# A two-layer graph network on one core: shares turned three turns behind the scores, products four behind

## The edit

Three distances are moved by one turn. Transposing the shares goes from two to three turns behind the scores, and the products with the values, and with them the merges, from three to four. The factor buffers grow from four to eight, and the waits that are counted in turns follow. The gather's code has no edited line, but its second wait is written with `BEHIND` and its first is for the products of the group that had the buffer before.

```diff
-        TURNED, BEHIND, OUT = 2, 3, 16
+        TURNED, BEHIND, OUT = 3, 4, 16
...
-        fac = [s.sb(f"fac{i}", [P, CH]) for i in range(4)]
+        fac = [s.sb(f"fac{i}", [P, CH]) for i in range(U)]
...
-                    act(fac[j % 4][:, :], fall[j % 2][:, :], ACT.Exp).then_inc(fac_done, 1)
+                    act(fac[j][:, :], fall[j % 2][:, :], ACT.Exp).then_inc(fac_done, 1)
...
-                    if j % 2 == 0 and past(u, 3):
+                    if j % 2 == 0 and past(u, 4):
                         held["stores"] = nc.values_load_multi_w_load_instructions(
-                            t.need0[0:1, bass.ds(u * CH - 3 * CH, 2, CH)], engines=[mybir.EngineType.Activation],
+                            t.need0[0:1, bass.ds(u * CH - BEHIND * CH, 2, CH)], engines=[mybir.EngineType.Activation],
...
-                        if isinstance(u, int) and u >= GN - 2:
-                            eng.wait_ge(last_free, u - GN + 3)
+                        if isinstance(u, int) and u > GN - BEHIND:
+                            eng.wait_ge(last_free, u - GN + BEHIND)
                         else:
-                            eng.wait_ge(fac_done, u + 3)
+                            eng.wait_ge(fac_done, u + BEHIND)
```

More of the change, by code:

```diff
@@ L1154, in _ @@
                 final = nc.values_load_multi_w_load_instructions(
-                    t.need0[0:1, bass.ds(GN * CH - 3 * CH, 2, CH)], engines=[mybir.EngineType.Activation],
+                    t.need0[0:1, bass.ds(GN * CH - BEHIND * CH, BEHIND - 1, CH)], engines=[mybir.EngineType.Activation],
                     min_val=1, max_val=16 * NQ + 1, skip_runtime_bounds_check_because=why)[1]
-                for n in range(2):
+                for n in range(BEHIND - 1):
                     eng.wait_ge(stored, final[n])
@@ L1218, in merge @@
                         eng.wait_ge(acc_done, i)
-                    v.scalar_tensor_tensor(acc[:, o, :], acc[:, (o - 1) % ACCS, :], fac[j % 4][:, c:c + 1],
+                    v.scalar_tensor_tensor(acc[:, o, :], acc[:, (o - 1) % ACCS, :], fac[j][:, c:c + 1],
                                            p_o[c // 2][:, VE * (c % 2):VE * (c % 2) + VE], ALU.mult, ALU.add
```

## The program it belongs to

```python
Q, K, V = ((enh @ W + b).reshape(N, H, D) for W, b in ...)      # H = 4 heads, D = 64
mod_k = K[src] + 0.2 * rel_w[edge_relations][:, None, :]
scores = jnp.einsum('ehd,ehd->eh', Q[dst], mod_k) / D ** 0.5
seg_max = jax.ops.segment_max(scores, dst, num_segments=N)
ex = jnp.exp(scores - seg_max[dst])
denom = jax.ops.segment_sum(ex, dst, num_segments=N)
agg = jax.ops.segment_sum((ex / denom[dst])[:, :, None] * V[src], dst, num_segments=N)
```

## Baseline

| what | value |
|---|---|
| time, median of 3 (lowest to highest) | 5311.19 us (5310.01 to 5316.54) |
| span of the profiled execution | 6485.7 us |
| TensorE matmul busy | 5220.5 us, 80% |
| VectorE busy | 4026.9 us, 62% |
| GpSimd busy | 3450.1 us, 53% |
| ScalarE busy | 2464.8 us, 38% |
| moved by DMA | 1012.12 MB, 156 GB/s |

### Profiler output for the unedited kernel

How to read it: one execution, slowest core, us unless ns; L and a number is a source line. 1 busy time by engine, 2 the same in 40 slices (tenths; PEclk the granted TensorE clock), 3 DMA queues, 4 the chain that set the end, 5 groups by cost and what they waited for, 6 DMA issues and landing times. The chain is left out here.

```text
span 6485.7 us, 135713 instructions
## 1 busy us (share of the span) xinstructions
PE 5220.5 (80%) x35890; PEld 3523.2 (54%) x35891; DVE 4026.9 (62%) x12083; ACT 2464.8 (38%) x9191; POOL 3450.1 (53%) x3692
## 2 busy tenths in 40 slices
PE   5567777777777777787789578888888988888888
PEld 3345555555555555555545245555555555555555
DVE  4546666666666666666677356666666666666663
ACT  3333444444444444444422023333343433343334
POOL 3355555555555555555534465555555555555550
PEclk8879888999899999999989789999999999999998
DMA  4467666666666666666556444444444444444341
GB/s 142 135 181 212 186 190 188 192 190 189 190 189 191 190 190 191 188 190 185 176 173 219 129 135 121 127 125 127 124 129 125 131 122 124 124 127 124 115 125 32
DMA packets 530784, 1012.12 MB, mean 156 GB/s; under 512 B 78704, under 2 KB 316228, under 8 KB 530482
## 3 DMA queue, kind: packets, MB, share of 16 engines
q0 software_dynamic: 222064, 682.28, 36.7%
q1 hardware_dynamic: 183208, 177.93, 8.7%
q10 hardware_dynamic: 125274, 149.65, 7.6%
HBM read 877.62 MB, written 135.15 MB: 156 GB/s over the span
## 5 line engine op out<-in xcount | busy, mean ns | idle before, releaser
L932 POOL DMA_INDIRECT at_kv<-kv_rows,at_idx x1760 | 1674.8, 952 | 1236.3 <-remote 493.0
L1912 POOL DMA_INDIRECT rm_xg<-tx_rows,rm_src x1568 | 1489.3, 950 | 1172.1 <-PE rm_pa L1959 551.8
L1959 PE MATMUL rm_pa<-rm_xg,rm_oh 128*126 x3750 | 1116.5, 417 | 236.4 <-issue 105.0
L2325 DVE SCALAR_TENSOR_TENSOR rm_acc<-rm_acc,rm_kp,rm_pa 126x256 f32<-126x256 f32 x1875 | 897.3, 479 | 474.1 <-PE rm_pa L1959 161.7
L1959 PEld LDWEIGHTS rm_pa<-rm_xg,rm_oh 128*126 128x126 f32 x3750 | 659.6, 197 | 600.4 <-issue 509.5
L1123 ACT ACTIVATE at_ex<-at_p_s,at_ntop 128x128 f32<-128x128 f32 x1760 | 501.4, 367 | 1049.3 <-DVE at_ntop L1201 723.1
L1064 PE MATMUL at_p_o<-at_kv,at_pt 128*64 128x129 f32 x7040 | 602.4, 288 | 227.7 <-issue 196.4
L1029 PE MATMUL at_p_k<-g_ident,at_kv 128*128 128x128 f32 x3520 | 549.5, 302 | 210.0 <-issue 119.5
L1219 DVE SCALAR_TENSOR_TENSOR at_acc<-at_acc,at_fac,at_p_o 128x129 f32<-128x129 f32 x1760 | 612.7, 348 | 155.7 <-remote 82.6
L1193 DVE TENSOR_REDUCE at_cmax<-at_p_s 128x4 f32<-128x512 f32 x440 | 301.1, 684 | 602.9 <-DMA pre_rows_i<-pad_edge_type,pre_edge_i 572.2
L2133 ACT ACTIVATE rm_pr<-rm_psc,rm_ntop 126x126 f32<-126x126 f32 x1200 | 421.7, 364 | 628.1 <-DVE rm_ntop L2352 411.8
(11 more groups left out here) (315 smaller groups left out, 6969.0 us busy)
## 6 DMA issues: line engine op xcount, KB each, us to landing
at_row<-rows ACTq DMA_DIRECT2D x220, 256.0 KB
agg_rows<-rm_acc SPq DMA_DIRECT2D x300, 126.0 KB
rm_st<-agg_rows ACTq DMA_DIRECT2D x75, 504.0 KB
rm_srow<-agg_rows ACTq DMA_DIRECT2D x75, 504.0 KB
tx_rows<-up_tx SPq DMA_DIRECT2D x49, 768.0 KB, 3.6
at_kv<-kv_rows,at_idx POOLq DMA_INDIRECT x1760
rm_xg<-tx_rows,rm_src POOLq DMA_INDIRECT x1568
sums<-at_acc SPq DMA_DIRECT2D x196, 64.5 KB
```

The lines of the kernel that those rows point to most:

```text
L932: eng.indirect_dma_start(out=kv[j][:, c, 16:16 + KV], out_offset=None, in_=t.kv, in_offset=bass.IndirectOffsetOnAxis(ap=idx[:, o:o + 1], a ...
L1912: eng.indirect_dma_start(out=xg[:, g % XR, :], out_offset=None, in_=t.tx, in_offset=bass.IndirectOffsetOnAxis(ap=of[:, g:g + 1], axis=0),) ...
L1959: eng.matmul(p_a[q % BANKS][0:WR, 0:D], oh[:, q % OR, :], xg[:, bass.ds(at[q], 1), :].rearrange("p g c -> p (g c)"), start=True, stop=True ...
L2325: v_.scalar_tensor_tensor(acc[:, q % AR, :], acc[:, (q - 1) % AR, :], kp[0:WR, q % AR:q % AR + 1], p_a[q % BANKS][0:WR, 0:D], ALU.mult, AL ...
```

## A guess before measuring

The prediction took TensorE's own work to fill nearly all of each attention turn. It summed -3.9 us of waits, +2 us for an extra turn and a few us of gather waits to about +1 us: 5312 us, range 5288 to 5345 us.

## Timing with the edit

Run time stayed within half a per cent, up by 0.27%.

The kernel after takes 5325.34 us (median of 7 runs, 5322.95 to 5332.03) against 5311.19 us for the kernel before (7 runs): ratio 1.0027, 95% interval 1.0018 to 1.0037. That is 14 us slower, and a ratio of 1.0000 lies outside the interval.

What follows compares the result with a forecast made beforehand.

Steps and rivals of the forecast that it cites:

- no change as the likeliest case: Whole kernel: the time stays the same, predicted 5312 us; chance 0.42.
- the forecast's own sum: Whole kernel: -3.9 us of waits, +2 us for the extra turn, a few us of gather waits; about +1 us.
- TensorE's own work is nearly all of the turn: Attention stage: TensorE busy 5.13 us in each of 440 turns, against an estimated turn of about 5.3 us.
- the transposes had little to win: Attention stage, transposes of the exponentials: 1.1 us already spare, only 3.9 us of waits for the exponentials to win.
- the way to the faster side: Idle time before the transposes: a tenth of 395.1 us is late exponentials, now hidden; about 5280 us; chance of faster 0.27.
- the extra turn at the end costs about 2 us: End of the attention stage: one turn more, about 2 us of TensorE and VectorE work.
- two turns of lead hold the gathers, for a cost of a few us: Attention stage, GpSimd's gathers: two turns, some 10.6 us, still hold two gathers and their landing; a few us of waits.
- The slow side named in the forecast: Attention stage: one turn in ten waits 1 us for a gather, giving 5355 us; chance of slower 0.31.

## Review

### Why the prediction was right in its range and wrong in its mechanism

The forecast was 5312 us, 5288 to 5345 us, with no change as the likeliest case. The kernel took 5325.34 us against 5311.19 us, in the range, but slower by 0.27%. That the time fell in the range owes more to the small size of the term that was misjudged than to the mechanism: the forecast's own sum was about +1 us and the change was +14 us.

**The main cause** is the gathers' shorter lead. With the products four turns behind the scores, a buffer comes free one turn later, and GpSimd, which issues the gathers, is held at its waits more often. GpSimd bounds the attention stage: a gather every 1.25 us, 5.00 us a turn, where TensorE needs 4.15 us once it has its data. From the matmuls that release a group's first gather to that gather it was 7.7 us before (median) and 2.8 us after, and the gathers released only at the last moment rose from 1 to 29. From the ninth turn on the gathers took 23.0 us more than 1.25 us each before and 42.5 us more after; the idle time in it went from 12.9 to 30.3 us. The kernel before, with its distances untouched and only the two waits of the gathers one turn later, took 5325.03 us (ratio 1.0028, interval 1.0019 to 1.0037), as much as the whole change.

**That TensorE's own work is nearly all of the turn** was wrong. It divided 2259 us of busy time by 440 turns, 5.13 us, and set that beside a turn of 5.3 us. But the 5.3 us had been shrunk from the profile's 6485.7 us to the timed 5311 us, and the 5.13 us had not; shrunk alike it is 4.2 us (an estimate). In a second profile of the unchanged kernel, 5311.6 us long, TensorE is busy for 1936 of the 2270 us of the stage, and with its data at hand it repeats every 4.15 us (read in the kernel after).

**That the transposes had little to win** was right. Three turns behind in place of two took away no wait for the exponentials, since none is listed in either profile of normal length: the exponentials were ready 2.7 us ahead of their transposes before (median; 0.36 us at the least) and 8.2 us after. The 395.1 us without a releaser, on which the way to the faster side rested, were 76.1 us in the second profile of the unchanged kernel and 76.1 us after, 440 times each: the rest belonged to that longer execution, and the extra turn hid nothing of it.

**That the extra turn at the end costs about 2 us** was right: from the last keys to the last merge it is 13.6 us before (2504.7 to 2518.3) and 15.6 us after (2525.9 to 2541.5).

**That two turns of lead hold the gathers, for a cost of a few us,** is the step that failed. It compared a lead of some 10.6 us with two gathers and their landing (from the last gather's start to the keys it is about 5 us) and looked at TensorE's waits for gathers, 20.6 us in the longer profile. In the profile of normal length those were 571.3 us before, so TensorE was waiting for gathers all along, and 605.2 us after. It had GpSimd's 5.0 us a turn beside an estimated 5.3, and did not ask what a pause of GpSimd itself costs. An engine that needs 5.00 us of a 5.03 us turn has nothing to spare, so a pause is paid in full. The term was put at a few us; it is 19.5 us in the profiles, 17.4 us of it idle time of GpSimd, and with the two waits alone made later the timed loss was 13 us. The slow side named in the forecast (a wait of 1 us in one turn of ten, 5355 us) had the right sign and was more than twice too large: GpSimd lost 0.04 us more a turn on average.

**That it takes late data to make the lead cost** was then tried: with gathered rows of 1 KB in place of 2 KB (half of the data left out, all waits kept), the two depths took 5304.68 and 5304.99 us. With the full rows they are 14 us apart. GpSimd's idle time in the gathers fell to 3.8 us before and 6.8 us after.

One part is open. In the profiles the stage ends 23.2 us later after the change (last merge 2541.5 against 2518.3), more than the kernel lost, and the rest of the kernel was 8.8 us shorter (2784.5 against 2793.3 us). These are single executions. With only the waits later, the stage ended 12.9 us later and the rest took 2784.8 us; over all seven profiles the rest took 2784.5 to 2793.3 us, the longest in the kernel before. How much of the 8.8 us is chance is left open; the timed medians carry the verdict.

### What to carry to other kernels

Before a stage is made deeper, find the engine whose own interval equals the turn, from the starts of its instructions and not from its busy share: here GpSimd showed 65% busy over the kernel, TensorE 89%, and GpSimd was the bound of the stage, since the 0.30 us between gathers are not counted as busy. Where the buffers are fixed in number, a longer way from filling to freeing is a shorter lead for whoever fills them; if that engine is the bound, each of its pauses is paid in full. A profile whose span is a fifth longer than the timed runs is no ground for per-turn sums; where one is used all the same, every term has to be scaled alike.

### What the runs showed of the hardware

Each gather of 128 rows took GpSimd 1.25 us from start to start, 0.95 us shown and 0.30 us between, whether the rows had 1 KB or 2 KB (medians of 1.254 and 1.251 us in the kernel before): the turn was 5.03 us with 243 GB/s moved in the stage and 5.05 us with 144 GB/s.

In the kernel after, right behind a wait of 1.97 us for data, TensorE's granted clock was 0.60 over 4.3 us, between 1.00 in the 6 us ahead and 1.00 from 2217 us on; the sixteen score matmuls took 1.78 us in place of 1.09. Of the two levels, 1.00 is 2.4 GHz; the stretch was at 1.2 GHz for most of its length. From the start of the keys to the start of the products it took 4.27 us in place of 2.74 us in the turn ahead. There the late gather cost TensorE 1.5 us more than the wait itself.

In four turns of the kernel after, the second gather of the group stood behind 1.69 to 1.70 us of idle time in place of 0.30 (at 548.5, 883.3, 1552.1 and 2221.29 us). The program has no wait there, the profile names no releaser, and the kernel before has no such pause. The four turns (50, 116, 248 and 380) are multiples of 22 turns apart. The walk has 19 turns of that series (28, 50 and so on to 424), and these four are the only ones in which the first gather of the group had been held. In the kernel before with both waits of the gathers one turn later the series has one held turn (138), with the same pause; in the kernel after with the third gather's wait set back it has five (50, 138, 226, 336, 380), again with the same pause. So what comes up once in 88 gathers goes unseen in the gathers' spacing where GpSimd is not held, and costs 1.39 us behind a hold: 5.6 us in the profile of after, a part of what the shorter lead costs. What it is, is open.
